# Cross-attention of a gated layer on one core: probabilities transposed by VectorE and DMA instead of TensorE

## The chip, the core and the metric

The kernel runs on one core of one Trainium2 chip. The number that counts is the device time of one execution in microseconds (us). In the rows below PE is TensorE's matmul, PEld its weight load, DVE is VectorE, ACT ScalarE, POOL GpSimd, SP SyncE; SPq and ACTq are the DMA-issuing sides of SyncE and ScalarE.

## What is computed

The reference, cut to what matters here (16 sequences of 128 rows, width 256, 16 heads of 64, context width 192, one extra "null" key and value per head; then 8 experts, of which each row uses one):

```
h   = norm(norm(x) , g_norm)
q   = h @ Wq ;  k, v = split(ctx @ Wkv) ;  heads of 64 ; null k, v put in front
sim = (q k^T) / 8 ;  attn = softmax(sim)
a   = layer_norm((attn @ v) @ Wout, g_out)
x   = x + tanh(g_xattn) * a
h2  = norm(x) ;  p = softmax(h2 @ Wr) ;  e = argmax(p)
x   = x + tanh(g_ffn) * max(p) * (gelu(h2 @ W1[e] + b1[e]) @ W2[e] + b2[e])
```

## The kernel before

It is written by hand for five engines, each with its own instruction stream; semaphores order them. The 16 sequences form 4 groups of GT = 4. A **unit** n is one group g and one pair of heads hp (n = 8g + hp, 32 units). Per unit TensorE projects q and k of the two heads for the four sequences (`project_q`, L692; `project_k`, L680), scores 8 pairs of sequence and head into the PSUM bank pair ps_s (`score`, mask rows L726, products L733), transposes the 8 normalised 128x128 blocks of probabilities into the banks ps_b and ps_c (`turn_probs`, L768), multiplies them with v (`weigh`, L781, into ps_c) and adds the two heads' share of the output projection to ps_acc (`add_out`, L750, twelve matmuls because o and Wout are each split into a high and a low part). The v projections (`project_v`, L702) and `side` jobs are spread over the units: transposes of the next group's context and x (hp 0 to 3), its null scores (hp 4), the transposes of the router's input h2 (`turn_h2`, L804, hp 5), router logits (L810, hp 6) and counts (hp 7). Once a group, `turn_null` and `add_null` (L798) add the null values.

The softmax of a unit: VectorE takes the maxima of both halves (`maxima`, L1509, L1513, L1516), ScalarE the exponentials with their sums (`exponentials(n, 0)`, `(n, 1)`, L1031, four blocks each), VectorE the denominators and reciprocals (L1522, L1527), GpSimd multiplies (`normalise`, L594). VectorE copies the transposed probabilities to SBUF (`take_probs`, L1540). ScalarE then takes the high part of ps_c (`oT_high`, L1043) and VectorE the low part (`oT_low`, L1545). The router of the group before is cut into parts (`router`, 0 to 4, 6, 7), which VectorE works in `after_maxima`, `after_first_denominator` and `after_keys`, at places fixed by hp: parts 7, 4 and 6 behind the maxima of hp 0, 5 and 7, part 1 ahead of the k copy of hp 3, parts 0, 2 and 3 behind the k copy of hp 2, 3, 4; in the last group all parts come in hp 2 to 6. `take_attention` (L1386) copies ps_acc in hp 1, `take_k` is L1176. GpSimd normalises the next group's x in hp 1 (`norm_x`, L576).

The order on each engine is written out in the loops over n. On TensorE: score(n), add_out(n-2), add_null, turn_probs(n-1), project_q(n+1), project_k(n+1), weigh(n-1), project_v, side(n), turn_null. On ScalarE: exponentials(n,0), the q copy (`take_q`, L1026), exponentials(n,1), oT_high(n-1), v copies, side, null copy. On VectorE: maxima, after_maxima, take_probs(n-1), denominator(n,0), after_first_denominator, take_k(n+1), after_keys, denominator(n,1), null_probs, oT_low(n-1), v copies, side. SyncE loads the inputs, fills the list of rows for the experts in device memory (L418, eight fills of 2.2 MB), and later loads expert weights and rows.

After the last unit comes the expert phase: tiles of 128 rows, `hidden` (L929), gelu on ScalarE (L1108), `outputs` (L939), `finish` on VectorE, a scattering DMA by GpSimd. The router of the last group is worked between the first tiles, beginning with `take_attention(NG - 1)`; the tables of the remaining tiles follow from it.

## Time and profile before

| | us |
|---|---|
| median of 3 runs | 531.22 |
| lowest and highest | 528.5, 533.2 |
| the profiled execution, its own time | 531.34 |
| its span (first to last instruction) | 529.2 |
| attention units: first score starts / first expert output products | 34.47 / 371.73 |
| mean granted TensorE clock, share of full | 0.968 |

The span is read in three stages: a setup of some 34 us, in which weights are loaded and split; the 32 units; the expert phase. A start and a duration are given in us from the span's start, except "mean ns".

### The profile page before, as it was taken

The numbers are of one execution on the slowest core, as the hardware profiler recorded it, in microseconds if no ns is written. First come the engines' busy times: TensorE is split into PE (matmuls) and PEld (weight loads), VectorE is DVE, ScalarE is ACT, GpSimd is POOL, SyncE is SP. The second block draws the span as 40 slices with busy tenths as digits, with TensorE's granted clock in tenths as the row PEclk, the third lists the DMA queues.
The fourth block names the chain that finished last, engine by engine and source line by source line (L and its number), as shares of the span: only waits on it lengthen the run. The fifth ranks groups of instructions, "written<-read, shape, count | busy, mean of one in ns | idle before, by whom it ended". The sixth has DMA issues, their size and how long they took to land.

```text
span 529.2 us, 10391 instructions
## 1 busy us (share of the span) xinstructions
PE 486.0 (92%) x3571; PEld 419.1 (79%) x3571; DVE 318.5 (60%) x900; ACT 223.2 (42%) x840; POOL 153.2 (29%) x158
## 2 busy tenths in 40 slices
PE   5778899999999999999999989958999899999995
PEld 5467788888878887888887868747888799999994
DVE  3978876655697657698657796874745222222222
ACT  2315264645554645554645544521343133322231
POOL 3773631221522224622224322250204011111011
PEclk9879799999999999999999999969989999999998
DMA  7920557866500000000000000057934999999980
GB/s 201 311 69 1 172 161 245 294 200 228 157 2 2 0 1 25 19 1 2 1 1 27 17 1 1 1 210 255 377 116 159 359 376 359 343 328 323 326 287 17
DMA packets 60798, 79.08 MB, mean 149 GB/s; under 512 B 5254, under 2 KB 53833, under 8 KB 60748
## 3 DMA queue, kind: packets, MB, share of 16 engines
q1 hardware_dynamic: 58080, 73.99, 42.6%
q0 software_dynamic: 1728, 4.23, 2.1%
q8 instruction: 28, 0.46, 0.3%
q10 hardware_dynamic: 940, 0.21, 0.2%
q14 instruction: 22, 0.18, 0.1%
HBM read 55.96 MB, written 22.99 MB: 149 GB/s over the span
## 4 chain that ended last, share of the span: by engine, by line
PE 73%; DVE 20%; issue 3%; DMA 2%; ACT 1%; SPq 1%; POOL 0%; DVEq 0%; POOLq 0%
PE ps_acc L750 8%; PE ps_c L939 7%; PE ps_s L929 6%; PE ps_acc L929 6%; PE ps_b L702 6%; PE ps_a L692 6%; PE ps_b L939 6%; PE ps_c L781 5%; PE ps_d L680 5%; PE ps_s L733 4%; DVE rowmax L1509 2%; PE ps_b L768 2%; PE ps_c L768 2%; DMA wk_raw<-in_L_xattn_Wkv_dram 2%; DVE probsT L1540 2%
## 5 line engine op out<-in xcount | busy, mean ns | idle before, releaser
L1031 ACT ACTIVATE probs<-ps_s,nmax 128x128 f32<-128x128 f32 x256 | 90.3, 365 | 87.5 <-DVE nmax L1513 87.5
L594 POOL TENSOR_TENSOR probs<-probs,recip 128x512 f32<-128x512 f32 x64 | 67.6, 1057 | 202.6 <-DVE recip L1527 202.6
L750 PE MATMUL ps_acc<-wout_split,oT 128*128 128x256 f32 x384 | 56.9, 300 | 9.7 <-DVE oT L1545 7.1
L750 PEld LDWEIGHTS ps_acc<-wout_split,oT 128*128 128x128 f32 x384 | 50.1, 199 | 14.1 <-DVE oT L1545 11.2
L622 POOL DMA_INDIRECT out_dram<-y_sb,xs_sb x20 | 19.8, 991 | 127.6 <-DVE y_sb L1579 121.0
L1509 DVE TENSOR_REDUCE rowmax<-ps_s 128x4 f32<-128x512 f32 x64 | 44.0, 687 | 20.4 <-PE ps_s L733 18.4
L692 PE MATMUL ps_a<-x_split,wq_split 128*128 128x512 f32 x192 | 53.8, 416 | 2.6 <-DVE wq_split L1209 2.6
L1031 ACT ACTIVATION_READ_ACCUMULATOR probs<-ps_s,nmax 128x1 f32 x256 | 52.4, 204 | 0.0
L1108 ACT ACTIVATE hT<-ps_acc,b_cur 128x128 f32<-128x128 f32 x80 | 22.8, 368 | 51.6 <-PE ps_acc L929 46.9
L692 PEld LDWEIGHTS ps_a<-x_split,wq_split 128*128 128x128 f32 x192 | 34.9, 196 | 9.5 <-DVE wq_split L1209 3.5
L781 PEld LDWEIGHTS ps_c<-probsT,v_sb 128*64 128x64 f32 x512 | 28.1, 139 | 18.1 <-issue 9.3
L680 PE MATMUL ps_d<-ctx_split,wk_split 128*128 128x512 f32 x160 | 42.2, 394 | 0.0
L781 PE MATMUL ps_c<-probsT,v_sb 128*64 128x128 f32 x512 | 35.9, 283 | 6.5 <-DVE probsT L1540 6.5
L702 PE MATMUL ps_b<-wv_split,ctx_split 128*128 128x512 f32 x140 | 40.0, 415 | 1.3 <-DVE wv_split L1232 1.3
L929 PEld LDWEIGHTS ps_s<-xsT,w_sb 128*128 128x128 f32 x320 | 38.4, 198 | 2.4 <-issue 2.0
L929 PE MATMUL ps_s<-xsT,w_sb 128*128 128x128 f32 x320 | 38.9, 282 | 1.3 <-issue 1.3
L1108 ACT ACTIVATE hT<-ps_s,b_cur 128x128 f32<-128x128 f32 x80 | 22.6, 371 | 41.3 <-PE ps_s L929 36.6
L929 PEld LDWEIGHTS ps_acc<-xsT,w_sb 128*128 128x128 f32 x320 | 37.1, 192 | 1.7 <-issue 1.3
L929 PE MATMUL ps_acc<-xsT,w_sb 128*128 128x128 f32 x320 | 37.5, 276 | 0.7 <-DVE xsT L1489 0.6
L1026 ACT ACTIVATE qT<-ps_a 128x512 f32<-128x512 f32 x32 | 19.1, 597 | 41.6 <-PE ps_a L692 41.6
L1176 DVE COPY kT<-ps_d 128x512 f32<-128x512 f32 x32 | 22.0, 687 | 24.2 <-PE ps_d L680 24.1
L939 PE MATMUL ps_b<-w_sb,hT 128*128 128x256 f32 x160 | 36.2, 380 | 0.0
(221 smaller groups left out, 855.2 us busy)
## 6 DMA issues: line engine op xcount, KB each, us to landing
w_sb<-in_L_ffn_W_dram SPq DMA_DIRECT2D x40, 1024.0 KB, 8.2
rows_list<-filling SPq DMA_DIRECT2D x8, 2210.0 KB, 9.5
xs_sb<-rows_list SPq DMA_DIRECT2D x21, 130.0 KB, 4.7
b_sb<-in_L_ffn_b_dram SPq DMA_DIRECT2D x20, 128.0 KB, 8.7
x_sb<-in_x_dram SPq DMA_DIRECT2D x4, 512.0 KB, 9.4
ctx_sb<-in_ctx_dram SPq DMA_DIRECT2D x4, 384.0 KB, 4.9
wq_raw<-in_L_xattn_Wq_dram SPq DMA_DIRECT2D x1, 1024.0 KB, 11.8
wout_raw<-in_L_xattn_Wout_dram SPq DMA_DIRECT2D x1, 1024.0 KB, 12.3
```

The costliest lines, as they stand in the source:

```text
L594: pool.tensor_tensor(part, part, over(recip[:, half, :], 2, P), ALU.mult).then_inc(probs_ready, 1)
L680: ins = pe.matmul(ps_d[:, :], wk_split[:, w, hp * P:(hp + 1) * P], ctx_split[:, g % 2, c, :], start=(i == 0), stop=(i == 4))
L692: ins = pe.matmul(ps_a[:, :], wq_split[:, w, k, hp * P:(hp + 1) * P], x_split[:, g % 2, t, k, :], start=(i == 0 and k == 0), stop=(i == 2 ...
L702: ins = pe.matmul(v_bank(unit), ctx_split[:, g % 2, c, b * P:(b + 1) * P], wv_split[:, w, half * GP:(half + 1) * GP], start=(i == 0), stop ...
L750: ins = pe.matmul(ps_acc[:, b * D:(b + 1) * D], oT[:, o, b * P:(b + 1) * P], wout_split[:, w, hp, :], start=(hp == 0 and b % 2 == 0 and i ...
L781: ins = pe.matmul(ps_c[h * DH:(h + 1) * DH, b * P:(b + 1) * P], v_sb[:, half, b, at + h * DH:at + (h + 1) * DH], probsT[:, h * GT + b, :], ...
L929: ins = pe.matmul(ps_h[par][:, f * P:(f + 1) * P], w1_sb[j][:, c, f * P:(f + 1) * P], xsT[par][:, c, :], start=(c == 0), stop=(c == KD - 1))
L939: ins = pe.matmul(ps_y[par], hT[par][:, f, :], w2_sb[j][:, f, :], start=(f == 0), stop=(f == FC - 1))
L1031: ins = act.activation(probs[n % 2][:, half * GT + b, :], ps_s[:, half * GP + b * P:half * GP + (b + 1) * P], ACT.Exp, bias=nmax[:, half, ...
L1108: act.activation(hT[par][:, f, :], ps_h[par][:, f * P:(f + 1) * P], ACT.Gelu, bias=b1_cur[par][:, f:f + 1]).then_inc(h_sb[par], 1)
L1176: dve.tensor_copy(kT[:, :], ps_d[:, :]).then_inc(k_ready, 1)
L1509: dve.tensor_reduce(rowmax[:, half, :], ps_s[:, half * 512:(half + 1) * 512].rearrange("p (j n) -> p j n", n=P), AX_X, ALU.max).then_inc(r ...
```

## The change

The eight transposes of a unit leave TensorE. VectorE turns each 32x32 square of the probabilities within its own 32 partitions (`turn_squares`, two instructions of 128x512), into a new buffer `probs_sq` that has its squares sorted by target. A square that belongs on other partitions is moved there by DMA: 12 moves a unit of 32 partitions by 256 elements, issued by SyncE (`move_squares`); the four on the diagonal stay on their partitions and are copied by ScalarE (`copy_diagonal`). `probs_sq` and `probsT` exist twice. Weighing lags a unit more: weigh(n-2), oT_high(n-2), oT_low(n-2). On TensorE weighing, the side job and the v products come ahead of add_out(n-2), which now stands last but for the null work. The fills of the row list are issued by ScalarE, one in each of the units 3 to 10. The v products are spread otherwise in the first units and one position later in each group, and in one bank each waits for the copy of the one before. h2 is written in att_cur's place, nv_diag shares memory with the setup's buffers. At the end the moves of unit 31 are divided between SyncE and ScalarE, and the first expert's hidden products come ahead of weigh(31).

```diff
         def v_units(n):
             g, hp = divmod(n, HP)
-            if n < 4:
-                return ([(0, 0, b) for b in range(GT)], [(0, 1, 0), (0, 1, 1)], [(0, 1, 2)], [(0, 1, 3)])[n]
-            if hp < 4:
-                return [(g, 1, hp)]
-            return [(g + 1, 0, hp - 4)] if g + 1 < NG else []
+            if n < 2:
+                return ([(0, 0, 0), (0, 0, 1)], [(0, 0, 2), (0, 0, 3), (0, 1, 0)])[n]
+            if n < 5:
+                return [(0, 1, n - 1)]
+            if hp == 0:
+                return [(g, 0, GT - 1)]
+            if hp < 5:
+                return [(g, 1, hp - 1)]
+            return [(g + 1, 0, hp - 5)] if g + 1 < NG else []
...
+        MOVES = [(j, i) for j in range(NQ) for i in range(NQ) if i != j]
...
-            for e in range(E):
-                sp.wait_ge(scored, 2 * (e + 3))
...
+            def move_squares(n, moves):
+                sp.wait_ge(squares_turned, 2 * n + 2)
+                if n > 1:
+                    sp.wait_ge(weighed, n - 1)
+                for j, i in moves:
+                    sp.dma_start(probsT[n % 2][i * SQ:(i + 1) * SQ, j, :, :],
+                                 probs_sq[n % 2][j * SQ:(j + 1) * SQ, i, :, :]).then_inc(probsT_in[n % 2], 16)
+
+            for n in range(UNITS - 1):
+                move_squares(n, MOVES)
+                g, hp = divmod(n, HP)
+                if hp == 3 and g + 2 < NG:
+                    sp.wait_ge(side_ps, TASK_OF[g, 1] + 1)
+                    load_context(g + 2)
...
+            e = expert_of(0, 0)
+            first_weights(e, 0, 0, reused=False)
+            sp.wait_ge(early_ready, 2)
+            sp.wait_ge(listed, 16 * GT * (NG - 1))
+            rows(0, 0, reused=False)
+            move_squares(UNITS - 1, MOVES[0::2])
+            second_weights(e, 0, 0, reused=False)
+            for j in range(1, NB):
...
+                at = V_UNITS.index(unit)
+                if at > 1:
+                    pe.wait_ge(v_by_act, v_counts(V_UNITS[at - 1])[0])
+                    pe.wait_ge(v_by_dve, min(v_counts(V_UNITS[at - 1])[1], len(V_BY_DVE)))
...
-            def turn_probs(n):
...
-                pe.wait_ge(pT_ready, 2 * n + 2)
+                if n > 0:
+                    pe.wait_ge(oT_low_ready, n)
+                pe.wait_ge(probsT_in[n % 2], 16 * len(MOVES) * (n // 2 + 1))
+                pe.wait_ge(diagonal_ready, n + 1)
...
             for n in range(UNITS):
                 score(n)
-                if n >= 2:
-                    add_out(n - 2)
-                if n >= 2 and (n - 1) % HP == 0:
-                    add_null(n // HP - 1)
-                if n >= 1:
-                    turn_probs(n - 1)
                 if n + 1 < UNITS:
-                    pe.wait_ge(q_ready, n + 1)
                     project_q(n + 1)
                     project_k(n + 1)
-                if n >= 1:
-                    weigh(n - 1)
+                if n >= 2:
+                    weigh(n - 2)
+                side(n)
...
                 for unit in v_units(n):
                     project_v(unit)
-                side(n)
+                if n >= 2:
+                    add_out(n - 2)
+                if n >= 2 and (n - 1) % HP == 0:
+                    add_null(n // HP - 1)
                 if n % HP == 0 and n > 0:
                     turn_null(n // HP - 1)
+            weigh(UNITS - 2)
             add_out(UNITS - 2)
-            turn_probs(UNITS - 1)
+            turn_rows(0, 0)
+            pe.wait_ge(exp_done, 2 * UNITS)
+            hidden(0, 0)
             weigh(UNITS - 1)
             turn_null(NG - 1)
-            turn_rows(0, 0)
             add_out(UNITS - 1)
             add_null(NG - 1)
...
+            def copy_diagonal(n):
+                act.wait_ge(squares_turned, 2 * n + 2)
+                if n > 1:
+                    act.wait_ge(weighed, n - 1)
+                for j in range(NQ):
+                    rows = slice(j * SQ, (j + 1) * SQ)
+                    ins = act.activation(probsT[n % 2][rows, j, :, :], probs_sq[n % 2][rows, j, :, :], ACT.Copy)
+                ins.then_inc(diagonal_ready, 1)
...
                 exponentials(n, 0)
                 if n + 1 < UNITS:
                     take_q(n + 1)
+                if n >= 1:
+                    copy_diagonal(n - 1)
+                if n >= 2:
+                    oT_high(n - 2)
                 exponentials(n, 1)
-                if n >= 1:
-                    oT_high(n - 1)
+                side(n)
                 for unit in v_units(n):
                     take_v(unit)
-                side(n)
                 if n % HP == 0 and n > 0:
                     take_null(n // HP - 1)
+                if 3 <= n < 3 + E:
+                    fill_rows(n - 3)
...
+            def turn_squares(n):
+                if n > 1:
+                    dve.wait_ge(probsT_in[n % 2], 16 * len(MOVES) * (n // 2))
+                    dve.wait_ge(diagonal_ready, n - 1)
+                for half in range(2):
+                    rows = slice(half * GT, (half + 1) * GT)
+                    dve.wait_ge(probs_ready, 2 * n + half + 1)
+                    dve.transpose(probs_sq[n % 2][:, :, rows, :].rearrange("p i t b -> p t i b"),
+                                  probs[n % 2][:, rows, :].rearrange("p t (i a) -> p t i a", i=NQ)
+                                  ).then_inc(squares_turned, 1)
...
                 if n >= 1:
-                    take_probs(n - 1)
+                    turn_squares(n - 1)
                 denominator(n, 0)
                 after_first_denominator(n)
                 if n + 1 < UNITS:
                     take_k(n + 1)
+                if n >= 2:
+                    oT_low(n - 2)
                 after_keys(n)
                 denominator(n, 1)
                 null_probs(n)
-                if n >= 1:
-                    oT_low(n - 1)
...
-            take_probs(UNITS - 1)
+            oT_low(UNITS - 2)
+            turn_squares(UNITS - 1)
+            norm_rows(0, 0)
+            take_rows(0, 0)
             oT_low(UNITS - 1)
```

## Rows read from the trace of the kernel before

**Rows 1.** Busy us (and instructions) of PE, PEld, DVE, ACT, POOL; clock, DMA, GB/s.

```profile
208.00:287.00 79.00, 77.01 (x629) 64.60 (x626) 59.02 (x172) 41.95 (x168) 27.17 (x27) 1.00 0.02 8
...
340.00:360.00 20.00, 12.99 (x97) 11.05 (x95) 13.29 (x47) 6.29 (x28) 8.09 (x8) 0.74 0.42 146
```

**Rows 2.** Order of time, unit 23 until score 24: start, duration, engine, line.

```profile
267.80 0.39 PE L726 MATMUL ps_s<-mask_bias,head_one 64*128 64x512 bf16 x2
...
269.01 1.69 PE L750 MATMUL ps_acc<-wout_split,oT 128*128 128x256 f32 x12
...
269.12 0.69 DVE L1509 TENSOR_REDUCE rowmax<-ps_s 128x4 f32<-128x512 f32 x1 [1.02 <-PE ps_s L733]
...
270.54 0.60 PE L768 MATMUL ps_b<-ident,probs 128*128 128x128 f32 x4
...
270.94 0.18 DVE L1290 TENSOR_REDUCE r_max<-logits 128x4 f32<-128x32 f32 x1
...
271.33 1.63 PE L692 MATMUL ps_a<-x_split,wq_split 128*128 128x512 f32 x6
...
271.76 0.20 ACT L1031 ACTIVATION_READ_ACCUMULATOR probs<-ps_s,nmax 128x1 f32 x1
...
272.03 0.68 DVE L1540 COPY probsT<-ps_b 128x512 f32<-128x512 f32 x1
...
273.00 0.60 ACT L1026 ACTIVATE qT<-ps_a 128x512 f32<-128x512 f32 x1 [1.04 <-PE ps_a L692]
...
275.05 1.43 PE L702 MATMUL ps_b<-wv_split,ctx_split 128*128 128x512 f32 x5
...
276.51 0.39 PE L726 MATMUL ps_s<-mask_bias,head_one 64*128 64x512 bf16 x2
```

**Rows 3.** Groups by line (busy, mean ns, idle), then two moments near 52 us.

```profile
L594 POOL TENSOR_TENSOR probs<-probs,recip 128x512 f32<-128x512 f32 x64 | 67.6, 1057 | 202.6 <-DVE recip L1527 202.6
...
L1012 ACT ACTIVATE wk_split<-wk_raw 128x1024 fp32r<-128x1024 f32 x2 | 2.0, 1048 | 3.3 <-DMA wk_raw<-in_L_xattn_Wkv_dram 3.3
...
51.63 3.17 DVE L1239 TENSOR_TENSOR wout_split<-wout_raw,wout_split 128x1024 fp32r<-128x1024 f32 x2
...
51.85 1.87 POOL L594 TENSOR_TENSOR probs<-probs,recip 128x512 f32<-128x512 f32 x1 [5.06 <-DVE recip L1527]
```

**Rows 4.** Order of time, VectorE: parts of the router and their operations.

```profile
232.67 2.43 DVE L1263 SCALAR_TENSOR_TENSOR att_cur<-att_cur,mv_a,gout_row 128x256 f32<-128x256 f32 x4
...
250.91 1.37 DVE L1281 TENSOR_SCALAR h<-stage,mv_h,rstd_h 128x256 f32<-128x256 f32 x4
...
279.64 0.18 DVE L1300 TENSOR_REDUCE r_sum<-r_b 128x4 f32<-128x32 f32 x1
...
282.18 0.17 DVE L1317 TENSOR_TENSOR taken<-taken,upto 128x8 f32<-128x8 f32 x1
```

**Rows 5.** GpSimd in unit 18, order of time; the group of the null projection.

```profile
219.08 4.83 POOL L576 TENSOR_SCALAR xn_cur<-x_sb,mv_x,rstd_x 128x256 f32<-128x256 f32 x4
...
L798 PE MATMUL ps_acc<-nw_rows,null_pT 64*128 64x256 f32 x32 | 8.0, 389 | 0.0
```

**Rows 6.** DMA: two issues in order of time; issues with size and us to landing.

```profile
3.14 0.58 ACTq L996 DMA_DIRECT2D mask_u<-in_mask_BxS_bf_dram  x2
...
4.33 1.43 SPq L398 DMA_DIRECT2D wk_raw<-in_L_xattn_Wkv_dram  x2
...
rows_list<-filling SPq DMA_DIRECT2D x1, 130.0 KB, 1.8
...
w_sb<-in_L_ffn_W_dram SPq DMA_DIRECT2D x40, 1024.0 KB, 8.2
```

**Rows 7.** TensorE, order of time: scores 3 and 25, the first expert output products.

```profile
70.07 0.39 PE L726 MATMUL ps_s<-mask_bias,head_one 64*128 64x512 bf16 x2
...
286.32 0.39 PE L726 MATMUL ps_s<-mask_bias,head_one 64*128 64x512 bf16 x2
...
371.73 3.62 PE L939 MATMUL ps_b<-w_sb,hT 128*128 128x256 f32 x16
```

156 lines of the change are left out of this document (69 added, 87 removed).

## The prediction

> **What bounds the kernel now.** I read the stretches first. In 208 to 287 us, one whole group of eight attention units, TensorE is busy 77.01 of 79 us; the reader is to see that nobody else is near that (VectorE 59.02, ScalarE 41.95) [rows 1]. Then one unit in order of time [rows 2]: from the score of unit 23 to that of unit 24 are 8.71 us, and TensorE's blocks fill them end to end: score and mask 1.21, output projection 1.53, eight transposes 0.79 (270.54 to 271.33), q, k and weighing 3.72, v and a side job 1.46. ScalarE and VectorE wait for TensorE. So attention is TensorE-bound, and what it drops is worth its time only if nothing else is nearly as long.
>
> The profiled execution took 531.34 us (span 529.2), the median of the runs is 531.22 (528.5 to 533.2). I add to 531.3. Below 1% (5.3 us) is about what the measurement can't tell from no change.
>
> **What goes.** Eight transposes a unit, 0.79 us, 32 units: 25.3 us of TensorE. VectorE's two copies (0.68 each [rows 2]) turn into two square transposes.
>
> **What comes.**
> Squares on VectorE: not in the trace. Ends: 0.17 (the 128x4 instruction [rows 4]) and 1.59 (one of two 128x1024 operations from SBUF, 3.17 together, beside GpSimd [rows 3]). I take 0.69 as nearest: a copy of the same 128x512 [rows 2], the second one 0.6 behind the first.
> Diagonal copies on ScalarE: four of 32x256 a unit. Two 128x1024 copies from SBUF took 2.0 us, one 1.05 [rows 3], so the second costs 0.95, of which I give 0.10 to the start and 0.85 to the elements: 0.31 each, 1.3 for four. Ends: 0.2 each (the read of the accumulator [rows 2]) and 0.60 (a 128x512 copy).
> Moves: 12 issues on SP. Two small ones took 0.58 together, two larger 1.43: ends 0.29 and 0.72, taken 0.4 as they are small. Landing 1.8 at best (130 KB), 8.2 under load [rows 6]; taken 2. So 12 moves land 6.8 after the squares.
>
> **What becomes of the order.** Old: the oT work of a unit ran while TensorE did v, the side job and the next score, so the output projection seldom waited. New, the diagonal copies of n-1 and the oT work of n-2 stand in one row on ScalarE, and the projection of n-2 stands ahead of score n+1. That makes a ring from score to score:
> score to first maximum 1.32 (267.80 to 269.12); the next VectorE slot behind the maxima is at 3.14 (270.94); squares of n-1 end at 4.43; ScalarE ends its first half at 4.16 (271.76+0.20), the q copy 4.67, so the diagonal starts at 4.6 and ends 5.9; oT high of n-2, 0.60, ends 6.5; oT low, 0.69, ends 7.2; output projection of n-2, 1.53, then score n+1: 8.8 us. TensorE's own blocks without transposes are 7.9. So a unit with nothing else costs 8.8, where unit 23, which has a side job and part 6 of the router, cost 8.71; the 0.79 are gone from TensorE and become idle time on it. What VectorE does ahead of the squares now counts in full, less 0.15 that ScalarE's queue hides. Behind the waiting diagonal copy on ScalarE are queued oT high and the second half of the exponentials; behind the waiting projection on TensorE the next score.
> One middle group, by position (hp 0 to 7):
> hp0: router part 7, 279.64 to 282.35 plus a slot, 2.86 [rows 4]; 8.8+2.7+0.2 (null transpose) = 11.7.
> hp1: null projection at the end, 1.95 more (32 matmuls took 8.0 in four groups, 2.0 each [rows 5], a little of it overlapped): 10.75. VectorE's copy of the attention sum now waits for it, sits ahead of the second denominator and makes the next maxima 1.4 late.
> hp2: GpSimd's x normalisation (4.83 [rows 5]) starts behind the probabilities of that late denominator, some 3 into this unit, and ends 7.9 into it; the side transpose (0.45), v (1.3) and projection (1.53), now all behind it on TensorE, end 11.4.
> hp3: router part 1 (2.43 [rows 4]) ahead of the k copy (0.6) and oT low: squares 4.43, second reciprocal 4.85, part 1 7.3, k 7.9, oT low 8.6, projection 10.1, and a little lateness: 10.25.
> hp4: null scores, TensorE-bound: 9.6. hp5: part 4 (1.37 and three of 0.17 with slots, 1.9): with TensorE's wait for k in the h2 turn, 10.8. hp6: logits, TensorE-bound: 9.6. hp7: part 6, 1.09 (270.94 to 272.03 [rows 2]): 9.75.
> Sum 83.9, against 79.
> Units 3 to 24 took 216.3 (70.07 to 286.32 [rows 7]). New: units 3 to 8 have no router work, 8.8, 9.6, 8.8, 11.1 (null output), 8.8, 9.0 = 56.1; two groups 167.8; 223.9. **+7.6.** Units 0 to 2 wait for weights being split by VectorE; taken as unchanged.
> Last group: router parts are packed closer. Unit 25: 10.75. Unit 26: statistics (four operations of 128x256 and small ones, so the 1.9 to 2.0 of part 4) ahead of the squares, maxima 0.6 late, and part 1 ahead of oT low: 12.8. Unit 27: statistics again, then part 4 behind oT low while TensorE's h2 turn, v and projection wait for it: 14.6. Units 28 to 30: 9.6, 9.75, 11.5. Sum 69.0.
> Tail from score 31: maxima at 4.0 (VectorE in the row table), squares of 30 end 7.1, moves landed 13.9, weighed 15.0, oT low 16.4, squares of 31 end 17.7, six moves on each of two queues landed 21.9. The first expert's weights are issued behind the moves of 30, at 12, and land 8.2 later [rows 6]; its hidden products (taken as the 3.62 of its output products [rows 7]) fill the gap till 24.2; then weighing, oT, two projections: 30.1, and the output products start. Together 69.0+30.1 = 99.1 against 85.4 (286.32 to 371.73 [rows 7]): **+13.7.** The last attention sum is ready some 6 us later relative to the experts' products, and TensorE stands some 3.5 at the last h2 turn: **+3.5.**
> The unit table is worked with each engine in its order; fill writes moved to ScalarE (0.4 an issue in 8 units) lie in its idle time, and if that is gone cost up to 3. Other edits (buffers shared, v units shifted) I cost at nothing: the v products are the same number; a shift hurts only units 1 and 2, 0 to 4 us.
> Sum: 7.6+13.7+3.5 = 24.8; 531.3+24.8 = 556.
>
> VectorE's work changes from reading PSUM to SBUF. Where both went through SBUF together, GpSimd's normalisation took 1.87, not its mean of 1.06 [rows 3]. By the Trainium skill (SBUF — State Buffer, "SBUF: two separate sides") some VectorE forms and a GpSimd instruction exclude each other for a whole instruction; no run here shows yet whether a square transpose is such a form. Twelve moves: by the Trainium skill (DMA: Bandwidth & Descriptors, "Anatomy of one DMA") each has about 2.0 us fixed, an estimate of 25 us a unit if they went one after another; the trace lets issues follow at 0.3 to 0.7 with landings overlapped [rows 6], which decides for 6.8.
>
> **Rivals.**
> A, faster: TensorE stays the bound. The ring is shorter than worked out (diagonal 0.2 each, squares below 0.5), and late VectorE work is caught up elsewhere, as now. Decides if a bare unit takes under 8.2. Price: 531.3-25.3, and the tail's lesser part +5: 511. For: two of three ring terms are estimates. Against: the ring's known terms alone (3.14, 0.60, 0.69, 1.53, exponentials and q) give 7.4, and the router parts add to it.
> B: moves late. Weighing of n-1 is wanted 8.3 to 8.9 after its squares; 12 at 0.51 and a landing of 4 take 9.9, 1.0 to 1.5 over, 31 units: +35, 590. For: shared DMA engines in units 3 to 10. Against: the other twenty units have them nearly free.
> C: squares and GpSimd's normalisation hold each other up (by 1.87-1.06, some 0.8 to 1.0, as in [rows 3]; GpSimd is busy 27.17 of 79 [rows 1]): a third of the units' squares or so meet one and lose up to 1.0: +11, 567.
> D: what ring and saving cost and give cancels: 531.
> TensorE's clock is a cost without a case of its own: 0.74 of full speed where it was busy 12.99 of 20 us, 1.00 where busy 77.01 of 79 [rows 1]. I expect about 0.82 busy, between the two; at the lower of its levels (1.2 GHz for 2.4) each projection in the ring would be 1.5 longer.
> That the change doesn't do what it says: 32x32 squares turned and 12 of 16 moved give the whole transpose, so no.
>
> **Chances.** Forecast 0.50, B 0.13, C 0.12, A 0.15, D 0.10. Likeliest 556, own range 542 to 575. Range 522 to 588: it takes in C, D and the squares at up to 1.5 (+25); most of A and part of B are left out. Faster by over 1%: A and half of what lies between it and D, 0.17. Within 1%: 0.08. Slower: 0.75.
>
> **What would show it.** No L768; scores of bare units 8.8 apart; the output projection waiting for oT low in most units; two VectorE transposes of 0.69 and four ScalarE copies of 0.39 back to back ahead of oT high; units 10, 18 long by GpSimd; unit 27 the longest. Weighing waiting for DMA would show B; a square beside a normalisation over 1 us, C; TensorE busy over 95% in 208 to 287 with units near 8, A. Wrong altogether if the ring isn't score to score.

## The result, and the profile after

The changed kernel takes 607.41 us (median of four runs, 606.0 to 608.15), the kernel before on the same chip 532.21 (528.5 to 533.43): 1.142 times as long, 95% interval 1.136 to 1.149. The forecast of 556 had the direction and missed the size; 607 lies outside its range. Predicted were +24.8 us, measured are +75.2 between the medians. The profiled executions differ by 77.2 (spans 529.2 and 606.4), and the stages below are cut from these two traces, at the starts of the mask products (L746 in the changed kernel) and of the first expert's output products.

| stage | before | forecast | after |
|---|---|---|---|
| score 0 to score 3 | 35.6 | 35.6 | 35.65 |
| score 3 to score 25 | 216.25 | 223.9 | 261.2 |
| score 25 to score 31 | 57.2 | 69.0 | 78.3 |
| score 31 to the output products | 28.2 | 30.1 | 38.0 |
| from there to the end | 157.5 | 161.0 | 159.2 |

So 37 us of the miss lie in units 3 to 24, 9 in units 25 to 30, 8 in the end. The unit table of the prediction divides the 223.9 into 78.3 for units 3 to 10, 61.7 for 11 to 16 and 83.9 for 17 to 24; these took 104.5, 67.4 and 89.3. So 26 of the 37 us lie in the eight units that have the fills. Whole stretches first, in the columns of [rows 1]: score 17 to 25, score 25 to 31, score 3 to 11 and score 31 to the output products of the changed kernel.

```profile
241.60:330.87 89.27, 74.69 (x560) 60.38 (x559) 56.84 (x171) 53.91 (x199) 26.99 (x26) 0.96 0.16 42
330.87:409.17 78.30, 57.99 (x398) 47.77 (x398) 46.30 (x149) 39.16 (x146) 17.58 (x18) 0.85 0.14 38
69.70:174.19 104.49, 83.71 (x554) 68.04 (x554) 49.12 (x140) 53.31 (x198) 22.77 (x22) 0.87 0.61 189
409.17:447.17 38.00, 22.17 (x149) 19.17 (x148) 14.86 (x43) 11.94 (x38) 7.80 (x8) 0.72 0.59 195
```

TensorE was busy 77.01 of 79 us [rows 1]; now no engine is near full in any stage (TensorE 74.69 of 89.27 at most). Its mean clock is below full in all four, and lowest (0.72) where it waits most. From score 3 to the output products, in one window of each kernel, first before, then after:

```profile
70.07:371.73 301.66, 285.35 (x2298) 239.68 (x2298) 214.01 (x631) 150.77 (x604) 90.72 (x87) 0.98 0.26 83
```

```profile
69.70:447.17 377.47, 294.66 (x2080) 240.91 (x2079) 211.27 (x634) 199.05 (x730) 90.96 (x87) 0.88 0.34 104
```

In this window TensorE has the transposes of 30 units less to do (0.79 each, 23.7) and one weighing more (1.1), and is nevertheless busy 9.3 longer: about 32 us of its busy time (9.3 + 23.7 - 1.1) are there because products run at the low clock, the one thing in these rows that accounts for it (0.98, then 0.88 in the mean). Of the +75.8 us of the window, 9.3 are this busy time and 66.5 are idle time: 82.8 where it was 16.3.

The new operations, from the groups by line (busy, mean ns, idle before), and the moves by their source line:

```profile
L1051 ACT ACTIVATE probsT<-probs_sq 32x256 f32<-32x256 f32 x128 | 52.7, 412 | 27.6 <-DVE probs_sq L1576 20.4
...
L1576 DVE STREAM_TRANSPOSE probs_sq<-probs 128x512 f32<-128x512 f32 x64 | 41.7, 690 | 1.1 <-DVE taken L1349 0.8
```

```profile
L427 SPq DMA_DIRECT2D probsT<-probs_sq x378: 507/591/2006, 48.8 to 431.1; - x189
...
DMA to landing us min/median/max: 1.8/1.9/7.4
```

The square transposes cost what was taken, the landing too (1.9 after the start of the issue, for 2). An issue takes 0.59 in the median and up to 2.0, where 0.4 was taken. It is longer beside a fill: here are SyncE's twelve issues for unit 4, with fills under way from 94.3 to 113.8, and for unit 21, with none:

```profile
101.40 11.50 SPq L427 DMA_DIRECT2D probsT<-probs_sq  x12
```

```profile
300.11 7.48 SPq L427 DMA_DIRECT2D probsT<-probs_sq  x12
```

The ring of the prediction is there. It shows in a unit that has nothing else and whose moves are on time, such as unit 7:

```profile
125.19 0.39 PE L746 MATMUL ps_s<-mask_bias,head_one 64*128 64x512 bf16 x2
...
128.34 1.30 DVE L1576 STREAM_TRANSPOSE probs_sq<-probs 128x512 f32<-128x512 f32 x2
...
129.12 1.09 PE L786 MATMUL ps_c<-probsT,v_sb 128*64 128x128 f32 x16
...
129.72 1.68 ACT L1051 ACTIVATE probsT<-probs_sq 32x256 f32<-32x256 f32 x4
...
131.42 0.60 ACT L1058 ACTIVATE oT<-ps_c 128x512 fp32r<-128x512 f32 x1
...
132.05 0.69 DVE L1582 TENSOR_TENSOR oT<-ps_c,oT 128x512 fp32r<-128x512 f32 x1 [1.56 <-ACT oT L1058]
...
132.80 1.69 PE L768 MATMUL ps_acc<-wout_split,oT 128*128 128x256 f32 x12 [1.23 <-DVE oT L1582]
...
134.42 0.39 PE L746 MATMUL ps_s<-mask_bias,head_one 64*128 64x512 bf16 x2
```

Squares, diagonal copies back to back, high part, low part, projection, next score: 9.23 us from score to score, where 8.8 was forecast. The diagonal takes 1.68, not 1.3. (Not every unit is bound by the ring: unit 20, with the null scores, takes 9.58 with TensorE busy throughout, as forecast.) Now unit 6, whose score is at 106.14 and which took 19.05 instead of 11.1; a fill was issued at the end of unit 5 (fills land 9.5 later in the median):

```profile
103.80 0.38 ACTq L1100 DMA_DIRECT2D rows_list<-filling  x1
...
104.81 15.71 SPq L427 DMA_DIRECT2D probsT<-probs_sq  x19
...
108.84 1.29 PE L696 MATMUL ps_d<-ctx_split,wk_split 128*128 128x512 f32 x5
...
115.05 1.98 PE L786 MATMUL ps_c<-probsT,v_sb 128*64 128x128 f32 x16 [4.92 <-DMA probsT<-probs_sq]
116.96 5.71 PE L844 MATMUL ps_a<-wout_raw,nv_diag 128*128 128x256 f32 x16
```

TensorE waits 4.92 us for moves, and behind the wait its products run at the lower level (1.2 GHz): weighing takes 1.98 for 1.09. This is rival B, late moves, in its plainest form; 19 moves take 15.7 us of SyncE here. The view of waits does not always name the DMA: where its landing is not in the trace, it has "issue" instead. The last two lines are TensorE's waits ahead of weighing, 24.4 us in 13 places.

```profile
PEld ps_acc L768 <- DVE oT L1582: 50.8, 21, 5.5
...
PEld ps_c L786 <- issue: 35.8, 31, 5.3
...
PE ps_c L786 <- issue: 16.5, 9, 4.7
...
PE ps_c L786 <- DMA probsT<-probs_sq: 7.9, 4, 4.9
```

At the end SyncE is busy with the moves of unit 30 until 423. It issues the first expert's weights 14.9 after score 31 (409.17), and the weighing of unit 31 comes behind the hidden products. SyncE's own timeline, then TensorE's:

```profile
389.76 33.00 SPq L427 DMA_DIRECT2D probsT<-probs_sq  x36
424.05 0.40 SPq L449 DMA_DIRECT2D w_sb<-in_L_ffn_W_dram  x1
...
428.03 3.71 SPq L427 DMA_DIRECT2D probsT<-probs_sq  x6
```

```profile
431.18 5.65 PE L883 MATMUL ps_s<-xsT,w_sb 128*128 128x128 f32 x32 [0.72 <-DVE xsT L1521]
...
436.75 1.09 PE L786 MATMUL ps_c<-probsT,v_sb 128*64 128x128 f32 x16
```

### The profile page after: what moved, and what is told of

Read it like the earlier page. It is cut to its first block, busy times and chain, and to the rows that moved or that the text cites. A ratio compares the mean times of both kernels' runs of the same rounds, so it can differ in the third digit from the quotient of the medians.

```text
span 606.4 us, 10484 instructions
## 1 busy us (share of the span) xinstructions
PE 492.2 (81%) x3315; PEld 415.4 (68%) x3315; DVE 313.9 (52%) x899; ACT 273.3 (45%) x969; POOL 152.6 (25%) x158
## 3 DMA queue, kind: packets, MB, share of 16 engines
q1 hardware_dynamic: 58688, 68.30, 35.6%
## 4 chain that ended last, share of the span: by engine, by line
PE 53%; DVE 23%; issue 7%; SPq 6%; ACT 6%; DMA 3%; POOL 0%; DVEq 0%; POOLq 0%; ACTq 0%
PE ps_acc L768 8%; PE ps_s L883 6%; PE ps_acc L883 6%; PE ps_b L893 6%; PE ps_c L893 6%; SPq L427 6%; DVE rowmax L1541 5%; PE ps_s L753 4%; ACT probsT L1051 3%; PE ps_b L722 3%; PE ps_c L786 3%; DVE probs_sq L1576 2%; DVE oT L1582 2%; DMA wk_raw<-in_L_xattn_Wkv_dram 2%; ACT oT L1058 2%
## 5 line engine op out<-in xcount | busy, mean ns | idle before, releaser
L1037 ACT ACTIVATE probs<-ps_s,nmax 128x128 f32<-128x128 f32 x256 | 90.7, 363 | 111.7 <-DVE nmax L1545 110.9
L610 POOL TENSOR_TENSOR probs<-probs,recip 128x512 f32<-128x512 f32 x64 | 67.6, 1057 | 266.6 <-DVE recip L1559 266.6
L768 PE MATMUL ps_acc<-wout_split,oT 128*128 128x256 f32 x384 | 63.0, 323 | 42.9 <-DVE oT L1582 42.9
L768 PEld LDWEIGHTS ps_acc<-wout_split,oT 128*128 128x128 f32 x384 | 58.3, 226 | 52.2 <-DVE oT L1582 50.8
L1541 DVE TENSOR_REDUCE rowmax<-ps_s 128x4 f32<-128x512 f32 x64 | 44.0, 687 | 57.6 <-PE ps_s L753 56.8
L1051 ACT ACTIVATE probsT<-probs_sq 32x256 f32<-32x256 f32 x128 | 52.7, 412 | 27.6 <-DVE probs_sq L1576 20.4
L786 PE MATMUL ps_c<-probsT,v_sb 128*64 128x128 f32 x512 | 38.3, 295 | 24.6 <-issue 16.5
L1582 DVE TENSOR_TENSOR oT<-ps_c,oT 128x512 fp32r<-128x512 f32 x32 | 22.1, 691 | 69.4 <-ACT oT L1058 69.4
L786 PEld LDWEIGHTS ps_c<-probsT,v_sb 128*64 128x64 f32 x512 | 30.2, 145 | 35.9 <-issue 35.8
L722 PE MATMUL ps_b<-wv_split,ctx_split 128*128 128x512 f32 x145 | 45.6, 449 | 0.1
L1576 DVE STREAM_TRANSPOSE probs_sq<-probs 128x512 f32<-128x512 f32 x64 | 41.7, 690 | 1.1 <-DVE taken L1349 0.8
L753 PEld LDWEIGHTS ps_s<-kT,qT 64*128 64x128 f32 x512 | 41.2, 222 | 1.4
L753 PE MATMUL ps_s<-kT,qT 64*128 64x128 f32 x512 | 41.1, 306 | 0.0
L883 PEld LDWEIGHTS ps_s<-xsT,w_sb 128*128 128x128 f32 x320 | 38.9, 200 | 3.1 <-issue 2.7
## 6 DMA issues: line engine op xcount, KB each, us to landing
wq_raw<-in_L_xattn_Wq_dram SPq DMA_DIRECT2D x1, 1024.0 KB, 12.3
```

Source lines behind the costliest of these rows:

```text
L610: pool.tensor_tensor(part, part, over(recip[:, half, :], 2, P), ALU.mult).then_inc(probs_ready, 1)
L722: ins = pe.matmul(v_bank(unit), ctx_split[:, g % 2, c, b * P:(b + 1) * P], wv_split[:, w, half * GP:(half + 1) * GP], start=(i == 0), stop ...
L753: ins = pe.matmul(ps_s[:, h * GP + b * P:h * GP + (b + 1) * P], qT[p, cols], kT[p, cols], start=False, stop=True, skip_group_check=True)
L768: ins = pe.matmul(ps_acc[:, b * D:(b + 1) * D], oT[:, o, b * P:(b + 1) * P], wout_split[:, w, hp, :], start=(hp == 0 and b % 2 == 0 and i ...
L786: ins = pe.matmul(ps_c[h * DH:(h + 1) * DH, b * P:(b + 1) * P], v_sb[:, half, b, at + h * DH:at + (h + 1) * DH], probsT[n % 2][:, :, h * G ...
L883: ins = pe.matmul(ps_h[par][:, f * P:(f + 1) * P], w1_sb[j][:, c, f * P:(f + 1) * P], xsT[par][:, c, :], start=(c == 0), stop=(c == KD - 1))
```

## The experiments

The theory after this reading has three parts: the ring, the moves (12 issues of 0.62 are a chain of 7.5 us plus a landing, longer under a fill), and the low clock behind long waits. Rivals: the ring alone; the shared DMA engines rather than the issues; the new order itself. All results are given as stages, in us (columns: score 0 to 3, 3 to 11, 11 to 17, 17 to 25, 25 to 31, 31 to the output products, from there to the end):

| kernel | time | 0-3 | 3-11 | 11-17 | 17-25 | 25-31 | end of attention | experts |
|---|---|---|---|---|---|---|---|---|
| before | 532 | 35.6 | 78.0 | 59.2 | 79.0 | 57.2 | 28.2 | 157.5 |
| after | 607.4 | 35.7 | 104.5 | 67.4 | 89.3 | 78.3 | 38.0 | 159.2 |
| e1 | 550.3 | 34.3 | 74.6 | 60.7 | 80.9 | 69.5 | 29.3 | 164.8 |
| e2 | 591.9 | 34.6 | 103.5 | 60.5 | 87.0 | 72.8 | 38.8 | 159.5 |
| e3 | 575.7 | 35.7 | 78.6 | 63.2 | 85.2 | 73.9 | 33.3 | 166.8 |
| e4 | 588.0 | 36.1 | 83.5 | 64.6 | 89.6 | 77.9 | 38.5 | 160.5 |
| e5 | 520.4 | 33.7 | 71.0 | 58.5 | 74.9 | 55.4 | 26.2 | 164.9 |
| e6 | 595.3 | 35.8 | 100.8 | 64.8 | 87.9 | 70.9 | 40.0 | 159.3 |
| e7 | 540.9 | 31.9 | 76.9 | 54.7 | 75.4 | 63.8 | 32.6 | 166.7 |
| e8 | 583.9 | 33.3 | 103.0 | 58.5 | 85.3 | 66.0 | 41.7 | 159.5 |
| e9 | 616.8 | 35.5 | 103.8 | 71.9 | 90.7 | 76.9 | 41.0 | 157.7 |
| e10 | 557.7 | 32.8 | 91.4 | 56.3 | 78.2 | 64.1 | 39.5 | 159.6 |
| e11 | 543.4 | 34.2 | 78.0 | 59.2 | 79.0 | 57.2 | 38.5 | 157.5 |
| e12 | 556.6 | 38.9 | 83.7 | 58.7 | 79.2 | 63.2 | 38.9 | 159.5 |
| e13 | 557.7 | 32.7 | 92.0 | 57.4 | 77.7 | 63.8 | 39.3 | 159.5 |
| e14 | 550.3 | 32.5 | 83.5 | 57.3 | 79.5 | 63.2 | 39.0 | 159.5 |
| e15 | 542.1 | 32.5 | 83.2 | 56.8 | 77.4 | 63.3 | 34.1 | 157.2 |
| e16 | 541.1 | 32.3 | 81.2 | 58.7 | 77.7 | 62.9 | 34.0 | 157.1 |

In e1, e3, e5 and e7 squares are missing or in the wrong place, so the output is not the reference's: the attention sums differ, rows go to other experts, and 21 tiles are worked instead of 20, some 7 us in the last column; read those by the stages. They were run once, the others four times.

**e1: no moves, no copies.**

```diff
-            dve.transpose(probs_sq[n % 2][:, :, rows, :] ...
+            dve.transpose(probsT[n % 2][:, :, rows, :] ...
-            move_squares(n, MOVES)
-            copy_diagonal(n - 1)
```

> The changed kernel without its 12 moves and without ScalarE's four diagonal copies: VectorE turns the squares straight into the buffer that is weighed, so 12 of 16 squares stay on the wrong partitions and the output is not the reference's. The order with weighing two units late, and the fills, are kept. Ring and late moves as the cause: the ring loses 1.7 us of ScalarE and the wait for landings, bare units (19 and 20, 9.6 to 10.2 apart now) fall to 8.0 to 8.3, units 3 to 24 from 261 to about 205 to 215 us, the score of unit 3 to the score of unit 25. Rival (the new order itself, with the projection of unit n-2 ahead of the next score, is what costs): units 3 to 24 stay above 240.

Units 3 to 24 took 216.1, a little over the 205 to 215 expected and far under 240. Units 5 and 7 took 8.07 both (before 8.61), but units 18 and 19, with GpSimd's normalisation and router part 1, took 11.7 and 10.0 (before 9.07 both). So the moves and copies cost 45 us in units 3 to 24 and 9 in each of the two stages behind; the new order by itself gives back what the removal saves.

**e2: diagonal copies behind the second exponentials.**

```diff
-                copy_diagonal(n - 1)
                 oT_high(n - 2)
                 exponentials(n, 1)
+                copy_diagonal(n - 1)
```

> The changed kernel with ScalarE's four diagonal copies behind its second half of exponentials instead of ahead of the high part of the head outputs; nothing left out. Ring through the diagonal as the cause in units without fills: 1.7 us leave the ring, bare units go from 9.6 to 10.2 down to 8.0 to 8.6, units 9 to 24 lose 16 x 1.0 to 1.6 = 16 to 26, total 580 to 590. Rival (landing of the moves is the bound there too): the weighing still waits and the total stays within 1% of 607. Both: units 4, 6 and 8 stay at 15 to 19.

591.9, 15.5 less. Units 5 and 7 fell to 8.07 both, as without moves and copies: behind the second exponentials the diagonal costs nothing there. Units 4, 6 and 8 stayed (17.4, 19.7, 16.2). Some units got longer, unit 22 most (14.29 for 10.47), in which weighing waited 1.57 us for moves; its window, then that of the same unit in e7:

```profile
286.69:300.98 14.29, 12.72 (x79) 10.93 (x79) 5.25 (x15) 6.39 (x25) 2.08 (x2) 0.76 0.17 44
```

```profile
249.18:258.71 9.53, 9.53 (x79) 7.98 (x79) 5.30 (x16) 5.21 (x21) 2.57 (x3) 1.00 0.01 2
```

The same 79 products: 12.72 us of TensorE for 9.53, at a mean clock of 0.76. A wait of 1.6 cost 4.8, two thirds of it by the clock. Not every wait does: in unit 7 of the changed kernel TensorE waited 1.23 us and the clock stayed at 1.00.

**e3: 4 moves of 96 partitions for 12 of 32.**

```diff
-                for j, i in moves:
-                    sp.dma_start(probsT[n % 2][i * SQ:(i + 1) * SQ, j, :, :],
-                                 probs_sq[n % 2][j * SQ:(j + 1) * SQ, i, :, :])
+                for s in moves:
+                    sp.dma_start(probsT[n % 2][SQ:P, s, :, :], probs_sq[n % 2][0:P - SQ, s, :, :])
...
-                    rows = slice(j * SQ, (j + 1) * SQ)
+                    rows = slice(0, SQ)
```

The last two lines are in `copy_diagonal`: ScalarE's four copies all stand on partitions 0 to 31.

> The changed kernel with 4 moves of 96 partitions in place of 12 of 32: the same bytes, but the squares land in wrong places and the output is not the reference's; ScalarE's copies are as many and as large. SyncE's issue as the cause (12 x 0.6 = 7.6 us a unit): SP is done 2 to 3 us after the squares, the weighing no longer waits outside the fills, units 4, 6, 8 fall from 17.6, 19.1, 15.4 to 12 or less, score 3 to score 25 from 261 to 235 to 245. Rival (the bytes and packets of moves and fills on the shared DMA engines): units 4, 6 and 8 stay above 15. Rival (the ring alone): only the units that waited for moves change, less than 10 us in all.

Units 4, 6 and 8 are 9.51, 12.15 and 8.84: the bytes are the same, the fills too, and the long units are gone. Units 3 to 24 fell from 261 to 227, more than expected (235 to 245). An issue of 96 partitions is no longer than one of 32, so for such moves it is the number that counts:

```profile
L427 SPq DMA_DIRECT2D probsT<-probs_sq x126: 511/595/1690, 52.0 to 390.8; - x126
...
DMA to landing us min/median/max: 2.0/2.1/7.2
```

Units 5 and 7 take 8.73 both, 0.5 less than the 9.23 of the changed kernel, and this is not the moves: the four copies, all on the same partitions here, start 0.31 apart instead of 0.42 and take 1.32 instead of 1.68. So some of the 34 us, at most half a us a unit, are theirs.

```profile
116.86 1.32 ACT L1051 ACTIVATE probsT<-probs_sq 32x256 f32<-32x256 f32 x4
```

**e4: smaller fills.**

```diff
-                act.dma_start(rows_list[e * CAP:(e + 1) * CAP, :] ... over(filling[:, :], 1, CAP // P))
+                act.dma_start(rows_list[e * CAP:e * CAP + 4 * P, :] ... over(filling[:, :], 1, 4))
```

> The changed kernel with fills of 4 x 128 rows of each expert's list instead of 17 x 128 (520 KB for 2210 KB); what is left unfilled is not read with these inputs, for which no expert gets over 364 rows. Fills on the moves' DMA engines as the cause of units 4, 6 and 8: these fall from 17.6, 19.1, 15.4 to 10 to 11, units 3 to 10 from 104 to about 82, total 583 to 590. Rival (ring and issue alone, the long units have another cause such as the clock): total within 1% of 607.

588.0 (583.1 to 590.7); the rows left unfilled are not read with these inputs. Units 4, 6, 8: 10.1, 12.9, 9.7; score 3 to 11 is 21.0 shorter, no other stage by more than 3. A fill now lands 3.4 us after its issue and the slowest move 3.9, for 9.5 and 7.4. So the long units need both, twelve issues and a large fill: e3 took one away, e4 the other.

**e5: the removal alone, in the old order.**

```diff
-                turn_probs(n - 1)
...
-                    dve.wait_ge(probs_turned, 2 * n + half + 1)
-                    dve.tensor_copy(probsT[:, half * GT:(half + 1) * GT, :], ...
+                    dve.transpose(probsT[:, rows, :] ..., probs[n % 2][:, rows, :] ...)
```

> The kernel before, with VectorE's squares turned straight from the probabilities into the buffer that is weighed, in the place of its copies, and without TensorE's eight transposes; 12 of 16 squares stay on the wrong partitions, so the output is not the reference's. Order, lag and fills as before. This prices the removal alone. TensorE as the bound of the old order: score 3 to score 25 falls from 216 by 22 x 0.79 to about 199, stages up to the experts' first output products from 337 to about 313. Rival (the old order has a chain of its own near 8.7 a unit): less than 8 us gained between scores 3 and 25.

204.4 for units 3 to 24, 11.8 less than before, between the two expectations (17 and under 8). From score 0 to the output products 17.5 are gained, where 25.3 had been counted.

**e6, e7, e8: the projection later.** e6 is the changed kernel with this edit, e7 has it without moves and copies, e8 has it with the edit of e2.

```diff
                 score(n)
+                if n >= 3 and (n - 3) % HP != HP - 1:
+                    add_out(n - 3)
...
-                if n >= 2:
+                if n >= 2 and ((n - 1) % HP == 0 or n == UNITS - 1):
                     add_out(n - 2)
```

> The changed kernel with the projection of unit n-2 issued behind the score of unit n+1 instead of ahead of it, but for the last unit of each group and unit 29; nothing left out. Ring as the cause of what is not moves: squares, diagonal, high and low part leave the score-to-score chain; the scores of units 17 to 25 span 89.3 now and about 80 to 83 then, 25 to 31 from 78.3 to about 68 to 72; units 4, 6 and 8 keep 15 to 19; total 585 to 592. Rival (the moves' landing is the bound everywhere, the projection only stands behind it): within 1% of 607.

595.3, 12 less; units 25 to 30 fell to 70.9 as expected, units 17 to 24 only to 87.9, not to 80 to 83.

> As e1_no_moves (no moves, no diagonal copies, output not the reference's), and the projection one place later, behind the next score. e1 took 80.9 for units 17 to 24 and 69.5 for 25 to 30. If what kept e1 above the kernel before is the projection's place in the ring with the router's parts, these fall to 72 to 75 and 58 to 62, total about 520 to 530. Rival (VectorE's own place of the router parts ahead of the squares, or the second maxima late): under 3 us gained in each.

Without moves the same edit takes units 17 to 24 from 80.9 to 75.4, which is within half a us of e5: in a middle group the place of the projection was all that the new order cost. Units 25 to 30 only fell to 63.8 (58 to 62 expected), total 540.9 with its extra tile, not 520 to 530.

> The changed kernel with both: diagonal copies behind the second exponentials and the projection behind the next score; nothing left out. Theory: both shorten the same chain, so together they give little over the larger one: units 17 to 24 about 80, total 578 to 588, still over the kernel before by the moves with the fills (21 us), the last group and the tail. Rival (they take two different waits): e2's gain of 15 and e6's add up.

583.9: 23.5 less than after, where e2 and e6 have 15.5 and 12.2. So they nearly add up, in the stages 11 to 17 (8.9 for 6.9 + 2.6) and 25 to 31 (12.3 for 5.5 + 7.4); the theory's "little over the larger" was wrong. What stays is 103.0 in units 3 to 10 and 85.3 in 17 to 24, against 76.9 and 75.4 without moves and copies. That the moves hold both is what e10 tests.

**e10: two queues.** e8, with SyncE issuing 8 of the 12 moves and ScalarE the other 4 behind its diagonal copies.

```diff
-                move_squares(n, MOVES)
+                move_squares(n, MOVES[0:8])
...
                     copy_diagonal(n - 1)
+                    for j, i in MOVES[8:12]:
+                        act.dma_start(...)
```

> e8_both_later with 4 of the 12 moves of a unit issued by ScalarE, behind its diagonal copies; nothing left out. The moves as a chain of their own (squares end 4.4 into the unit, 12 issues of 0.62, landing 1.9, wanted 4.1 into the next: 9.7 a unit at least, and a long unit with the low clock where it is missed, as units 17 and 22 of e8 with 14.4 and 12.9): eight issues end 2.5 earlier, units 17 to 24 fall from 85.3 to 76 to 80, units 3 to 10 from 103.0 to 85 to 94, total 558 to 570. Rival (the shared DMA engines, not the issues, are late): under 5 us gained. Rival (ScalarE with 2.4 us more a unit becomes the bound): total over 584.

557.7, 26 less than e8: 11.6 in units 3 to 10, 7.1 in 17 to 24, and ScalarE's four issues of 0.6 don't show. The issues on one queue were the chain there. Unit 6, beside a fill, is still 18.5.

**e11: the kernel before, with moves that nobody waits for.**

```diff
+            for n in range(UNITS - 1):
+                sp.wait_ge(scored, 2 * n + 2)
+                if n > 0:
+                    sp.wait_ge(spare_in, 16 * 12 * n)
+                for j in range(12):
+                    sp.dma_start(spare[rows, j // 4, :], filling[from_rows, 0:256]).then_inc(spare_in, 16)
```

> The kernel before with 12 moves a unit that nobody waits for, of the size of the changed kernel's, from the filling rows to a spare buffer, issued by SyncE behind each first score; nothing left out. Moves cost only by being waited for: within 1% of 531. Rival (their traffic on the SBUF and the DMA engines slows engines or loads): over 1% slower, some of it in units 3 to 10.

2.5% slower, yet not by traffic beside the engines: from score 3 to score 31 all four stages are those of the kernel before to 0.02 us. Score 17 to 25, to be held against [rows 1]:

```profile
207.33:286.33 79.00, 77.01 (x626) 64.57 (x624) 58.48 (x172) 41.97 (x167) 27.18 (x26) 1.00 0.19 50
```

All of it is the end, 38.5 for 28.2. SyncE is so full that it has fallen behind; the first expert's weights are issued 17.5 after score 31 (342.35), where they were issued 3.6 after it:

```profile
331.40 26.19 SPq L422 DMA_DIRECT2D spare<-filling  x36
359.84 0.41 SPq L448 DMA_DIRECT2D w_sb<-in_L_ffn_W_dram  x1
```

(SyncE here also waits, unit by unit, for the moves of the last unit to land, which makes its chain longer than in the changed kernel.)

**e9: idle time filled.** Eight products without use ahead of each weighing.

```diff
+                    last = [u for m in range(n) for u in v_units(m)][-1]
+                    pe.wait_ge(v_by_act, v_counts(last)[0])
+                    for j in range(8):
+                        pe.matmul(ps_b[:, (j % 4) * P:(j % 4 + 1) * P], ident[:, :], ident[:, :], ...)
                     weigh(n - 2)
```

> The changed kernel with eight products of 128x128 without use in each unit from 2 on, ahead of the weighing, where TensorE waits; nothing left out. They are as much work as the transposes that the change removed, 0.79 us at the full clock, 30 units: 23.7. From score 3 to the experts' first output products TensorE is busy 294.7 us, though the kernel before less its transposes would be 262.8 (285.3 - 22.5): 32 us of busy time are there only because products run at the lower clock behind a wait. Clock as amplifier: work in the waits keeps the clock up, mean clock over 0.93, total 585 to 600. Rival (the clock is a symptom, the chain sets the time): total within 1% of 607. Rival (TensorE is short of time): 615 to 631.

616.8: the time of the third (615 to 631), at its lower edge. The mean clock of the profiled execution rose from 0.904 to 0.939 (0.92 to 0.94 in all four), and the time did not fall: of 23.7 us of added products 9.4 show. The rest went into idle time or was won back by the clock, which this run does not separate. So it does not say what the low clock costs by itself; unit 22 of e2 shows it better.

**e12, e13, e14, e15: fills and the end.** e12 is e10 with the fills spread, four of them in units 0 to 2.

```diff
-                if 3 <= n < 3 + E:
-                    fill_rows(n - 3)
+                for e in range(E):
+                    if (0, 0, 1, 2, 5, 8, 11, 14)[e] == n:
+                        fill_rows(e)
```

> e10_two_queues with the eight fills issued in units 0 (two), 1, 2, 5, 8, 11 and 14 instead of one in each of 3 to 10; nothing left out. Fills cost in units that have no slack for moves (21 us for eight, 2.6 each, by e4_small_fills): four in the setup-bound units 0 to 2 cost nothing, the other four stand alone and cost 0 to 2.6 each: 10 to 20 us less than e10 if e10 still shows the fills, 0 to 5 if two queues have already hidden them. Rival: units 0 to 2 get longer by as much.

556.6, no gain: units 3 to 10 are 7.7 shorter, units 0 to 2 some 6 longer (unit 1 took 20.5), units 11 to 16 2.4. Behind the fills of units 5, 8 and 14 the next unit is as long as one without a fill (11.2, 11.0 and 8.6), behind that of unit 11 it is 1.7 longer. So a fill does not cost 2.6 wherever it stands; several in a row cost more.

e13 is e10 with the end in another order.

> e10_two_queues with the end put in another order, nothing left out: SyncE issues the first expert's weights ahead of the moves of unit 30, VectorE turns the squares of unit 31 ahead of the low part of unit 30, ScalarE issues its moves of unit 31 ahead of the high part of unit 30. From score 31 to the first output products e10 takes 39.5 (the changed kernel 38.0, before 28.2). Issue order at the end as the cause: weights 11 earlier, moves of 31 some 6 earlier, 39.5 falls to 30 to 34, total 549 to 553. Rival (VectorE's row table and the list's landing set the end): less than 2 us gained.

```diff
             first_weights(e, 0, 0, reused=False)
+            move_squares(UNITS - 2, MOVES[0:8])
...
-            oT_low(UNITS - 2)
             turn_squares(UNITS - 1)
+            oT_low(UNITS - 2)
```

557.65, the end unchanged at 39.3: the theory failed. Its trace says why. SyncE and ScalarE have issued the moves of unit 31 by 378.0, but its weighing stands behind the first expert's hidden products, which take 5.95 at the low clock:

```profile
374.27 3.70 SPq L427 DMA_DIRECT2D probsT<-probs_sq  x6
...
381.66 5.95 PE L886 MATMUL ps_s<-xsT,w_sb 128*128 128x128 f32 x32 [0.72 <-DVE xsT L1529]
...
387.53 1.10 PE L789 MATMUL ps_c<-probsT,v_sb 128*64 128x128 f32 x16
```

e14 is e13 with a fill in every second unit, 0 to 14.

```diff
-                if 3 <= n < 3 + E:
-                    fill_rows(n - 3)
+                for e in range(E):
+                    if 2 * e == n:
+                        fill_rows(e)
```

> e13_tail with the fills in units 0, 2, 4 to 14, one in every second. A fill that stands alone cost little in e12 (units 6 and 9 as without one), four in a row cost 12 in units 1 and 3. So units 0 to 10 take about 118 instead of e10's 124 and units 3 to 10 82 to 86, total 6 to 9 us under e13, 541 to 546, still over the kernel before by the last group (7) and the end (3 to 5). Rival (a fill costs its 2.6 wherever it stands): no change.

550.3 (549.97 to 550.59), 7.4 less, all of it in units 3 to 10 (83.5 for 92.0): a fill in every second unit costs less than eight in a row.

e15 is e14 with the hidden products last; VectorE also takes the low part of unit 31 one place earlier.

> e14_tail_fills_every_second with the first expert's hidden products behind the last null projection again, as in the kernel before, instead of ahead of the weighing of unit 31; nothing left out. In e13 (549 to 553 expected, 557.65 measured, the end unchanged at 39.3) the moves of unit 31 had landed some 7 us before its weighing, which stood behind hidden products of 5.95 us at the low clock, and the output products then waited for the attention sum. Chain through the attention sum as the cause: the end falls from 39.0 to 32 to 35, total 544 to 547. Rival (the moves' landing of units 30 and 31 sets the end): the hidden products only change places, under 2 us gained.

```diff
             turn_rows(0, 0)
-            hidden(0, 0)
-            weigh(UNITS - 1)
...
             add_null(NG - 1)
+            hidden(0, 0)
```

542.1, 8.2 less: the end took 34.1 for 39.0, and the experts 2.3 less. The hidden products, put forward to fill a gap, had delayed the attention sum, on which the norm and the output products wait.

**e16: a second ring.** e15, with ScalarE's second exponentials ahead of the high part.

```diff
-                oT_high(n - 2)
                 exponentials(n, 1)
+                oT_high(n - 2)
```

> e15_hidden_last with ScalarE's second half of the exponentials ahead of the high part of unit n-2; nothing left out. With the projection later, units with little work still take 8.63 to 8.64 (units 22, 28, 29, 30 and others) though TensorE is busy 6.46 to 7.85 in them: a second ring, score, q, k, weighing, high part, second exponentials, next score. Broken by this order: these units fall to 7.5 to 8.1, units 17 to 24 from 79.5 to 75 to 77, 25 to 30 from 63.2 to 58 to 61, total 6 to 9 us under e15, 536 to 541. Rival (VectorE's share of the unit or the moves set 8.63): unchanged within 2 us.

541.1 (540.6 to 541.4). This ring was real: units 23 and 29 fell from 8.64 to 7.77 and 6.58, with TensorE busy throughout. Unit 29 in e15, then in e16:

```profile
331.12:339.76 8.64, 6.64 (x61) 5.48 (x60) 5.59 (x18) 5.55 (x23) 1.53 (x2) 1.00 0.12 33
```

```profile
332.05:338.63 6.58, 6.58 (x61) 5.46 (x61) 4.79 (x16) 4.38 (x20) 0.71 (x1) 1.00 0.07 19
```

But the total is the same within 1 us: units 13, 21 and 28 became 12.2, 9.8 and 10.4 for 9.6, 9.0 and 9.5. In unit 13, beside a fill, weighing waits 2.00 us and the mean clock falls to 0.86. That shorter units leave the moves less time, and the waits for them take the gain back, fits this, but was not tested by itself. No version here that computes the reference is faster than the kernel before; e16 is 1.017 times as long (1.012 to 1.022).

## Why the prediction missed

**Step "what bounds the kernel now"** was right as far as it goes: TensorE was full. But that its 25.3 us are gone is not that they are won: e5 has 17.5, with moves, copies and lag left out.

**The ring** was right, and mis-sized a little. In unit 7 it is 9.23 for 8.8, and 0.38 of the 0.43 is the term "diagonal 1.3", which is 1.68: the copies were taken as 0.31 each (and as 0.39 under "what would show it"), and are 0.41 and 0.42 apart. Behind the second exponentials they would have been free in such a unit, e2. e1 has the order without copies and moves: 216.1 for units 3 to 24, 29.3 for the end, where the forecast with copies says 223.9 and 30.1. In the last six units the order itself was priced too low: e1 takes 69.5 there without copies, as much as the 69.0 forecast with them, and e3, with copies and quick moves, 73.9. Unit 26 was put at 12.8 and is 14.7 in both, unit 27 at 14.6 and is 15.2 and 17.3.

**The step that failed is "Moves".** It put an issue at 0.4, between 0.29 and 0.72, "as they are small", and had 12 landed 6.8 us after the squares. Without a fill the issues come 0.62 apart (twelve in 7.48, six in 3.71) and the last lands some 1.9 after its start: 8.7 to 8.8 after the squares in most units, up to 9.5 in those where one issue took longer. Beside the fills, for units 2, 4, 6 and 8, the twelve issues took 10.8 to 12.1, and the last move landed 12.1 to 13.9 after the squares. In unit 7 the squares end 4.45 in, and weighing stands 3.93 into a unit; so a unit must be 9.3 long for its moves to be in time even without a fill, half a us over the forecast's ring and just the length that the ring has. There is no slack left, and under a fill weighing waits 3.4 to 4.9 us in units 4, 6 and 8. Rival B was worked at 0.51 an issue, and the upper end of 0.72 [rows 6] was not tried (its own sum, 12 at 0.51 and a landing of 4, is 10.1 and not 9.9). e3 shows what the step is worth: with four moves a unit in place of twelve, and the shorter diagonal, the stages from score 3 to the output products are 78.6, 63.2, 85.2, 73.9 and 33.3, where the forecast has 78.3, 61.7, 83.9, 69.0 and 30.1. By the Trainium skill (SBUF — State Buffer, "The DMA setup-cost knee") every DMA transfer has a roughly fixed cost of some 2 us; the landing of 1.9 agrees. ("Anatomy of one DMA", the section of the Trainium skill that the prediction names, has the figure for DMAs that GpSimd issues, and these are SyncE's; twelve of 2.0 would be 24 us, not 25.)

**With it failed the fills' place, "in its idle time".** I priced ScalarE's issue and not the 9.5 us in which a fill shares the DMA engines with the moves: 21 us by e4. Rival B named this ("for: shared DMA engines in units 3 to 10") at 0.13; it is what happened, though its cause is two things together, its price was flat for 31 units, and its 590 was short of 607 too.

**The clock** had no price in the sum, and it has one behind long waits of TensorE, as in unit 22 of e2 (4.8 for 1.6). It makes about 32 us of busy time in all, some of it in idle time anyway. How much of the 75 it makes alone stays open; e9 could not separate it. The busy share of 0.82 that was expected for TensorE about came (74.69 of 89.27, 0.84, in units 17 to 24; 0.78 from score 3 to the output products), with mean clocks of 0.96 and 0.88.

**The end** (30.1 forecast, 38.0) has two causes: the moves, with which it is 8.7 longer than in e1 without moves and copies and 4.7 longer than in e3, and the hidden products, which the forecast took as filling a gap. e15 shows they were in the way. (The 21.9 at which the last moves were to land is 22.1 by its own terms; the forecast is the same with it.)

**Rival C** did not come: the squares take 690 ns in the mean and GpSimd's product 1057 (L610), as before. But no square met such a product in this order, so its price was not tested. Four squares ran wholly or mostly beside GpSimd's normalisation of x (at 165.7 to 166.3 and 258.6 to 259.2) and took 0.71 and 0.67, as all others. So the Trainium skill's rule (SBUF — State Buffer, "SBUF: two separate sides") of forms that shut each other out does not show in these. **Rivals A** and **D**, at 511 and 531, were nowhere near.

## What to carry to other kernels

Where a step becomes many small DMAs on one queue, write its chain down like an engine's: number of issues times the measured issue, plus landing, against the time from producer to consumer; for the moves here the number counted, not the bytes. Ask what else is on the DMA engines in that time, for the whole duration of the transfer and not only its issue: beside a large one the small issues themselves grew from 7.5 to 11 or 12 us a dozen. And price an engine's removed work by the next ring, not by its busy share (25.3 us removed, 17.5 won at best); a long wait put on TensorE can be paid again in products at half the clock.

## What was not expected of the hardware

A move of 96 partitions is issued in the time of one of 32 (595 and 591 ns in the median). Four copies of 32x256 by ScalarE start 0.42 us apart where each stands on the next 32 partitions, and 0.31 apart where all stand on the same (e3). 372 moves beside the old kernel slow no engine: TensorE is busy 77.01 us of 79.00 with them and without. A 32x32 square transpose of 128x512 from SBUF to SBUF takes as long as VectorE's copy of it from PSUM, 0.69.
